# All projections of queries, keys and values moved into the stretch that holds the first group's maxima alone

**Profiler page.** The page is one execution under the profiler, slowest core; times in us unless marked ns, Lnnn a source line. Parts: engine busy times, 40 slices in busy tenths (PEclk is TensorE's granted clock), DMA queues, the critical chain, the costliest instruction groups (busy, mean ns, idle before and its releaser), DMA issues. The chain is left out here.

```text
span 1977.9 us, 41654 instructions
## 1 busy us (share of the span) xinstructions
PE 1749.3 (88%) x15692; PEld 760.2 (38%) x15692; DVE 1522.6 (77%) x2379; ACT 1389.9 (70%) x2725; POOL 647.7 (33%) x1012
## 2 busy tenths in 40 slices
PE   2699999999999998998484899999999999998994
PEld 1122233223223325897361222232233223237894
DVE  4989988998999973543555889989988999954444
ACT  1289988888888886443331589888888898885341
POOL 2021044064233304574020210242264043133663
PEclk8599999999999999999695799999999999999997
DMA  3222232211010004675102111011111010015675
GB/s 117 78 95 86 102 122 94 90 40 40 29 36 23 18 3 131 194 246 169 69 0 64 33 35 29 24 34 35 31 44 35 21 54 19 2 33 168 208 243 201
DMA packets 82965, 153.05 MB, mean 77 GB/s; under 512 B 19473, under 2 KB 46609, under 8 KB 82769
## 3 DMA queue, kind: packets, MB, share of 16 engines
q1 hardware_dynamic: 73680, 131.67, 21.0%
q0 software_dynamic: 9088, 18.76, 2.7%
HBM read 93.93 MB, written 56.44 MB: 76 GB/s over the span
## 5 line engine op out<-in xcount | busy, mean ns | idle before, releaser
L971 DVE TENSOR_REDUCE nmax<-ps 128x2 f32<-128x1024 f32 x1024 | 1192.1, 1216 | 133.4 <-PE ps L1514 132.1
L795 ACT ACTIVATE pbuf<-ps 128x512 f32<-128x512 f32 x2048 | 1107.4, 596 | 177.9 <-PE ps L1500 159.8
L1529 PE MATMUL ps<-pbuf,vst 128*32 128x256 f32 x8192 | 656.2, 393 | 18.2 <-ACT ct L773 18.2
L1514 PE MATMUL ps<-ks,qs 48*128 48x512 bf16 x2048 | 412.8, 398 | 76.2 <-DVE nmax L971 38.7
L1500 PE MATMUL ps<-qs,ks 51*128 51x512 bf16 x2048 | 413.4, 390 | 0.5
L1529 PEld LDWEIGHTS ps<-pbuf,vst 128*32 128x32 f32 x8192 | 163.6, 108 | 380.7 <-issue 243.3
L1500 PEld LDWEIGHTS ps<-qs,ks 51*128 51x128 bf16 x2048 | 104.2, 93 | 413.5 <-ACT pbuf L795 336.8
L534 POOL CAST nm<-negm 128x16 bf16<-128x16 f32 x64 | 13.1, 205 | 739.1 <-DVE negm L979 738.0
L844 ACT ACTIVATE mh<-ps,wt 128x256 f32<-128x256 f32 x312 | 126.1, 471 | 144.9 <-PE ps L1638 144.9
L640 POOL DMA_INDIRECT y_scratch<-ysb,goes x156 | 151.5, 971 | 82.9 <-DVE ysb L1295 46.9
L1514 PEld LDWEIGHTS ps<-ks,qs 48*128 48x128 bf16 x2048 | 101.2, 95 | 174.0 <-DVE nmax L971 106.5
(11 more groups left out here) (212 smaller groups left out, 1277.9 us busy)
## 6 DMA issues: line engine op xcount, KB each, us to landing
wt<-in_w SPq DMA_DIRECT2D x78, 578.0 KB, 4.0
rows_scratch<-wt SPq DMA_DIRECT2D x52, 417.5 KB, 4.5
part_scratch<-qkv SPq DMA_DIRECT2D x32, 384.0 KB, 2.6
ks<-part_scratch SPq DMA_DIRECT2D x384, 32.0 KB
qs<-part_scratch SPq DMA_DIRECT2D x384, 32.0 KB
xt<-rows_scratch SPq DMA_DIRECT2D x78, 130.0 KB
qkv<-y_scratch SPq DMA_DIRECT2D x16, 512.0 KB, 7.1
y_scratch<-ysb,goes POOLq DMA_INDIRECT x156
```

The source lines that it names most:

```text
L795: act.activation(pbuf[:, step % 3, u, :], ps[:, s_bank(i), :], ACT.Exp, scale=SCALE).then_inc(s_taken, 1)
L971: dve.tensor_reduce(nmax[:, half, kh, 4 * j + 2 * u:4 * j + 2 * u + 2], ps[:, bank:bank + 2, :], AX.X, ALU.max, negate=True).then_inc(max_ ...
L1514: last = mm(ps[:, bank + hb, :], qs[G % 3][rows, pair, first:first + P], ks[G % 3][rows, pair, kh * 512:kh * 512 + 512], start=True, stop= ...
L1529: last = mm(ps[32 * u:32 * u + 32, PV_BANK, cut], vst[G % 2][:, s % 8, u, :], pbuf[:, (G * 16 + s) % 3, u, cut], start=(s % 8 == 0 and par ...
```

**Starting point.**

| | us |
|---|---|
| median of 3 runs | 1980.2 (1978.25 to 1980.69) |
| the profiled execution, its own time | 1979.75 |
| span of its trace, first to last instruction | 1977.9 |
| busy: PE / DVE / ACT / POOL | 1749.3 / 1522.6 / 1389.9 / 647.7 |
| mean granted TensorE clock | 0.948 of full |

**Task.**

```python
x = x + 0.5 * ffn(layernorm(x))          # layer 0
x = x + retention(layernorm(x))
x = x + 0.5 * ffn(layernorm(x))          # layer 1

def ffn(x):
    h = layernorm(x) * g1 + b1
    q, k, v = h @ Wq, h @ Wk, h @ Wv     # 16 heads of 8
    ctx = softmax(q @ k.T / sqrt(8)) @ v
    x = x + ctx @ Wo
    m = layernorm(x) * g2 + b2
    probs = softmax(m @ Wg)              # 8 experts, the best 2 taken and weighed
    return x + sum of the 2 experts' gelu(m @ W1 + b1) @ W2 + b2, by their weights
```

**Modification.** All four jobs of chunks 2 to 7 move from groups 0 to 9 into iteration -1: those of chunks 2 and 3 ahead of the first pair of maxima, those of chunks 4 to 7 one per step from step 1 on, the last ("v" of chunk 7) in step 1 of group 0. Normalization of chunks 2 to 7 goes from POOL to ACT: two chunks behind the first projections, the others behind the "turn" of two chunks earlier. POOL's splits of chunks 2 to 5 come before the first half of group 0's maxima, those of 6 and 7 behind it; SP's writes of the parts stand in the same places. The values of batches 2 and 3 get room of their own in two weight buffers that are free during the attention (`values_of`), so ACT no longer waits for POOL before it writes them.

```diff
...
 LOADS = 2 * 2 * len(Q_PARTS)
 
 
-def chunk_of(g):
-
-    if g >= 0 and g // 4 < BATCH - 1 and g % 4 < 2:
-        return 2 * (g // 4 + 1) + g % 4
-    return None
-
-
 def asides(g):
 
     jobs = {}
-    c = chunk_of(g)
-    if c is not None:
-        jobs.update({1: ("turn", c), 5: ("k", c), 7: ("q", c), 9: ("v", c)})
-    if g >= 0:
-        jobs[3] = ("nm", g, 1)
-    if g + 1 < GROUPS:
-        jobs[12] = ("nm", g + 1, 0)
+
+    def put(s, *job):
+        jobs.setdefault(s, []).append(job)
+
     b, gi = mixed_batch(g), g % 4
     if b is not None and gi < 2:
-        c = 2 * b + gi
-        jobs.update({0: ("cx", c), 2: ("wo", c), 13: ("zt", c), 15: ("lg", c)})
+        put(0, "cx", 2 * b + gi)
+        put(2, "wo", 2 * b + gi)
+    if g >= 0:
+        put(3, "nm", g, 1)
+    if g + 1 < GROUPS:
+        put(12, "nm", g + 1, 0)
+    if b is not None and gi < 2:
+        put(13, "zt", 2 * b + gi)
+        put(15, "lg", 2 * b + gi)
     if b is not None and gi == 2:
-        jobs[13] = ("pre", b)
+        put(13, "pre", b)
     if g == GROUPS - 1:
-        jobs[1] = ("cnt",)
-        jobs[14] = ("cx", CHUNKS - 2)
+        put(1, "cnt")
+        put(14, "cx", CHUNKS - 2)
+    if g == -1:
+        for c in (2, 3):
+            for what in ("turn", "k", "q", "v"):
+                put(0, what, c)
+        for c in (4, 5, 6, 7):
+            for n, what in enumerate(("turn", "k", "q", "v")):
+                if 4 * c - 15 + n < 16:
+                    put(4 * c - 15 + n, what, c)
+    if g == 0:
+        put(1, "v", CHUNKS - 1)
     return jobs
 
 
...
             for s in range(16):
                 if g >= 0:
                     order += [(layer, "s", g, s, 0), (layer, "s", g, s, 1)]
-                if s in jobs:
-                    order.append((layer,) + jobs[s])
+                order += [(layer,) + job for job in jobs.get(s, ())]
                 if g >= 0:
                     order += [(layer, "s", g, s, 2), (layer, "s", g, s, 3)]
     return {key: i for i, key in enumerate(order)}
...
                                          for n in ("rzt", "rq", "rk", "rqd", "rv", "rkd"))
             ram = at_("ram", [P, 512])
         v_sb = qkv[:, 4096:6144].rearrange("p (b t n) -> p b t n", b=2, t=KT)
+        values_of = [v_sb[:, 0], v_sb[:, 1]] + [wt[i][:, 0:KT * D].rearrange("p (t n) -> p t n", t=KT) for i in (3, 4)]
         part_sb = [qkv[:, 6144 + 1536 * i:7680 + 1536 * i].bitcast(BF16).rearrange("p (a n) -> p a n", a=3)
                    for i in range(2)]
         raw = [qkv[:, 9216 + 512 * i:9728 + 512 * i] for i in range(2)]
...
                         load_stacks(layer, g + 2)
                     if g >= 0:
                         stack_max(layer, g, 1)
-                    if chunk_of(g) is not None:
-                        write_parts(layer, chunk_of(g))
+                    if g < 0:
+                        for c in range(2, 6):
+                            write_parts(layer, c)
                     if g + 1 < GROUPS:
                         stack_max(layer, g + 1, 0)
+                    if g < 0:
+                        for c in range(6, CHUNKS):
+                            write_parts(layer, c)
                     if layer == 0 and g < 7:
                         clear_rows(range(CLEARS * (g + 1) // 8, CLEARS * (g + 2) // 8))
 
...
                 if G >= 2:
                     pool.wait_ge(pv_done, 16 * (G - 1))
                 pool.tensor_copy(vst[G % 2][:, :, :, 0:DH],
-                                 v_sb[:, b % 2, :, gi * 32:gi * 32 + 32].rearrange("p t (h d) -> p t h d", h=GH)
+                                 values_of[b][:, :, gi * 32:gi * 32 + 32].rearrange("p t (h d) -> p t h d", h=GH)
                                  ).then_inc(vst_ready, 1)
 
             def split_max(layer, g, half):
...
                 chain.link(pool.tensor_tensor(r, a, col[:, 0], ALU.subtract))
                 chain.link(pool.tensor_copy(col[:, 1], r))
                 pool.tensor_tensor(col[:, 2], r, col[:, 1], ALU.subtract).then_inc(nm_ready, 1)
-
-            def normed(layer, c):
-
-                if c >= 2:
-                    pool.wait_ge(s_filled, S_SLOT[layer, "turn", c - 2] + 1)
-                for j in range(4):
-                    t = c * 4 + j
-                    last = pool.tensor_scalar(az[c % 2][:, j * D:(j + 1) * D], x[:, t * D:(t + 1) * D],
-                                              rstd2[:, t:t + 1], shift[:, t:t + 1], ALU.mult, ALU.add)
-                last.then_inc(az_ready, 1)
 
             def split_chunk(layer, c):
 
...
                         residual(layer, 2 * b + gi)
                     if b is not None and gi == 3:
                         scatter(layer, b, range(0, KT // 2))
-                    if chunk_of(g) is not None:
-                        split_chunk(layer, chunk_of(g))
+                    if g < 0:
+                        for c in range(2, 6):
+                            split_chunk(layer, c)
                     if g + 1 < GROUPS:
                         split_max(layer, g + 1, 0)
+                    if g < 0:
+                        for c in range(6, CHUNKS):
+                            split_chunk(layer, c)
                     if b is not None and gi < 2:
                         norm2(layer, 2 * b + gi)
                     if b is not None and gi == 2:
                         add_before(layer, b)
                     if b is not None and gi == 3:
                         scatter(layer, b, range(KT // 2, KT))
-                    if chunk_of(g + 1) is not None:
-                        normed(layer, chunk_of(g + 1))
 
             def retain():
                 def one(c, u):
...
 
             def normed(layer, c):
 
+                if c >= 2:
+                    act.wait_ge(s_filled, S_SLOT[layer, "turn", c - 2] + 1)
                 for j in range(4):
                     t = c * 4 + j
-                    last = act.activation(az[c][:, j * D:(j + 1) * D], x[:, t * D:(t + 1) * D], ACT.Identity,
+                    last = act.activation(az[c % 2][:, j * D:(j + 1) * D], x[:, t * D:(t + 1) * D], ACT.Identity,
                                           scale=rstd2[:, t:t + 1], bias=shift[:, t:t + 1])
                 last.then_inc(az_ready, 1)
 
...
                 if what == "turn":
                     act.activation(ah[job[1] % 2], bank, ACT.Identity, scale=cols[:, 0:1],
                                    bias=cols[:, 1:2]).then_inc(s_taken, 1)
+                    if 2 <= job[1] < CHUNKS - 2:
+                        normed(layer, job[1] + 2)
                 elif what in ("k", "q"):
                     a, c = "kq".index(what), job[1]
                     if layer or c:
...
                     act.activation(raw[a], bank, ACT.Copy).then_inc(s_taken, 1)
                 elif what == "v":
                     b, half = job[1] // 2, job[1] % 2
-                    if b >= 2:
-                        act.wait_ge(vst_ready, layer * GROUPS + 4 * (b - 1))
-                    act.activation(v_sb[:, b % 2, 4 * half:4 * half + 4, :],
+                    act.activation(values_of[b][:, 4 * half:4 * half + 4, :],
                                    bank.rearrange("p (t n) -> p t n", t=4), ACT.Copy).then_inc(s_taken, 1)
                 elif what == "cx":
                     act.activation(cxt[job[1] % 2], bank, ACT.Copy).then_inc(s_taken, 1)
...
                 for c in range(2):
                     for what in ("k", "q", "v"):
                         aside(layer, (what, c))
+                for c in (2, 3):
+                    normed(layer, c)
 
             def keep_context(layer, g, half):
 
...
                         if s == 2 and g % 4 == 2 and mixed_batch(g) is not None:
                             expo(layer, mixed_batch(g))
                         for u in range(GH):
-                            if u == 2 and s in jobs:
-                                aside(layer, jobs[s])
+                            if u == 2:
+                                for job in jobs.get(s, ()):
+                                    aside(layer, job)
                             if g < 0:
                                 continue
                             i = S_SLOT[layer, "s", g, s, u]
...
                         if g >= 0:
                             score(layer, g, s, 0)
                             score(layer, g, s, 1)
-                        if s in jobs:
-                            aside(layer, jobs[s])
+                        for job in jobs.get(s, ()):
+                            aside(layer, job)
                         if g + 1 < GROUPS:
                             top(layer, g + 1, s, 0)
                         weigh_late(layer, g, s, 0)
```

**Effect.** New time over old: 0.9833, so faster.

The changed kernel takes **1945.97 us** (median of 4 runs, 1944.82 to 1947.11) against 1980.45 us before (median of 4); the ratio is 0.9833 with a 95% interval of 0.982 to 0.9845. One of the four runs before took 6209.56 us and is not in the ratio; without it their median is 1980.2. That is 34 to 34.5 us less, in the predicted range (1931 to 1952), 5.7 us above the predicted 1940.3.

What follows compares the result with a forecast made beforehand. VectorE bounds groups without added work, PE those with it. Groups 41.1, layer 0's front -2.7, layer 1's group 0 +2.0, stretch -1.0 make 39.4 us off 1979.75: 1940.3 us, range 1931 to 1952.

Steps and rivals of the forecast that it cites:

- The 41.1 us of the groups: Groups 0, 1, 4, 5, 8 and 9 lose their chunks: 20.6 us a layer, 41.1 us in both, taken as firm.
- The chain on POOL: POOL's splits of 3.8 us each become the pace; chunks 2 to 5 run until 73.7, with 5.5 us for four writes.
- The table load: The exponential's table load comes behind chunk 7's query copy and is exposed: 1.28 us, first exponential at 85.8 instead of 82.31.
- the second half of the maxima: Group 0, layer 0: SP's queue lands it at 111.4, while PE asks at 105.7; in layer 1 just in time.
- the late exponential: Start of group 0: first exponential 3.5 us late, of which VectorE's backlog hides about one, leaving 2.5 us.
- the front: From a layer's first reduction to group 1's mark: layer 0 loses 2.7 us, layer 1 gains 2.0 less 1 us.
- The stretch: Group 0's maxima, with added projections: 0 to 10 us longer, 1 us taken in layer 1; denser work frees the clock.
- The stand: Layer 0, group 0, step 8: PE waits about 5.7 us for the second half of the maxima.
- the first rival: The front costs more: half clock through the stretch, slower writes, or the stand dropping the clock; 1946 to 1954, chance 0.16.
- The clock in layer 1's group 0: Half clock persisting into group 0 costs 2.1 us; half was taken, so the group gains 2.0 us instead of 3.1.
- The forecast's case: Total time around 1940.3 us, between 1935 and 1946, chance 0.62.
- The slower rival: POOL's splits slowed beside VectorE's reductions: at 5.5 us each the gain is lost, at 6 us 1992; chance 0.03.

Runs made afterwards that it cites:

- e7_maxima_first: Changed kernel with SP stacking the second half of group 0's maxima ahead of clears and group 2's stacks, and the exponential's table loaded early in the stretch: 1933.86 us.
- e2_clears_behind: Changed kernel with layer 0's six clears of the stretch issued behind the second half of group 0's maxima on SP's queue: 1944.06 us.
- e4_no_projection: Changed kernel without the projections, splits and normalization of chunks 2 to 7, leaving out that part of the computation: 1930.17 us.

**Why the prediction was right, and where it was off.**

**Right, by its own steps.** The 41.1 us of the groups were 41.0. The chain on POOL came as worked out: splits from 37.22 to 52.06 and from 59.47 to 74.30 (predicted 37 to 52.2 and 58.5 to 73.7).

```profile
37.22 0.61 POOL L375 CAST qkv<-qkv 128x512 bf16<-128x512 f32 x1 [5.96 <-ACT qkv L730]
...
50.91 1.15 POOL L378 TENSOR_TENSOR qkv<-qkv 128x512 bf16<-128x512 f32 x1
59.47 0.61 POOL L375 CAST qkv<-qkv 128x512 bf16<-128x512 f32 x1 [7.40 <-ACT ah L722]
...
73.15 1.15 POOL L378 TENSOR_TENSOR qkv<-qkv 128x512 bf16<-128x512 f32 x1
```

The gap between is the wait for the four writes. The row at 59.47 names ScalarE, but the copy of chunk 4's keys that POOL needs was over at 52.5; layer 1's rows name the writes, and there it is 1066.08 - 1059.94 = 6.1 us from their first issue, where I had taken 5.5 between bounds of 2.6 and 10.4:

```profile
1059.94 2.79 SPq L393 DMA_DIRECT2D part_scratch<-qkv  x4
...
1066.08 0.61 POOL L375 CAST qkv<-qkv 128x512 bf16<-128x512 f32 x1 [7.82 <-DMA part_scratch<-qkv]
```

The table load was exposed and the first exponential came at 86.45, predicted 85.8:

```profile
84.54 0.60 ACT L730 ACTIVATE qkv<-ps 128x512 f32<-128x512 f32 x1 [1.67 <-PE ps L1440]
85.16 1.28 ACT L803 ACT_TABLE_LOAD   x1
86.45 3.05 ACT L803 ACTIVATE pbuf<-ps 128x512 f32<-128x512 f32 x6
```

The exponential starts right behind the load's 1.28 us. The Trainium skill's 1.4 us of drain beside it ("ScalarE: Activation LUTs", What ACT_TABLE_LOAD costs) did not show; the row decides. The copy before it waited for PE in layer 0, as its row says: the query projection ended at 84.51, POOL's split of chunk 6 at 84.43. So both paths ended together there, and POOL's chain was not the last alone. And PE asked for the second half of the maxima at 106.0 (predicted 105.7), stood for it in layer 0 and not in layer 1.

Part of this agreement is luck. The forecast left the first mark at 84.5 and added 2.5 us behind it for the late exponential. The mark itself came at 88.58, 4.1 us late, and the exponential led it by 2.13 us, as before (2.19): in layer 0 that term came to nothing, swallowed by the longer stretch. From the mark PE needed 17.4 us to its question instead of 21.2. The two errors cancel to 0.3 us.

**Off: the front, by 8.3 us in both layers together.** Layer 0's front was to lose 2.7 us and lost 7.65; layer 1's was to gain 1.0 and lost 2.4.
- *The stretch.* I took 1 us, in layer 1 alone, of a bound of 0 to 10; it was 4.3 and 4.0. In layer 0 it stood in for the late exponential, as said; in layer 1 it was added. VectorE idles 2.6 us in the two spells at the half clock (0.99 + 1.64). The mechanism was as I had it; the price of a job was higher (2.07 us for a key projection at 49.82 and 1.13 at the full clock, where I had 1.7 and 0.94 from projections back to back). I expected the denser stretch to free itself of the half clock. The Trainium skill ("TensorE: Matmul & The Clock Gate", Part 1) says that activity releases the throttle. The trace agrees by half: the clock did rise in the stretch, at 54.70, which the kernel before never showed (0.50 from 46.40 to 95.95), and fell again at 71.76.
- *The stand.* 7.55 us instead of 5.7: the stacks behind the clears took 11.1 us to issue, not 9.8, and the way out of the maxima 1.7 instead of 1.4.
- *The clock behind the stand.* Half of group 0 took 23.9 us, from 113.55 to the mark at 137.43, where 21.3 had been reckoned; in e7_maxima_first, at the full clock, it took 21.3 (104.78 to 126.05). So behind PE's idle 7.55 us the half clock cost another 2.6 us. I had this in the first rival, not in the forecast.
- *The clock in layer 1's group 0.* I put in half of 2.1 us for it. The group took 43.97 us, close to the 43.4 reckoned, but not for the reckoned reasons. The first exponential came 1.5 us later against the first mark than before, not 2.5, and 13.7 us of the group ran at the half clock, with PE busy throughout and VectorE for 8.80 us only (row below). In e2_clears_behind, whose edit does not touch layer 1, the exponential came 3.1 us later against the mark, but only 6.2 us of the group were at the half clock, and it took 41.88: the clock weighed more than the exponential.

```profile
1095.76:1109.42 13.66, 13.66 (x70) 4.05 (x69) 8.80 (x8) 8.00 (x17) 5.07 (x10) 0.50 0.37 114
```

Against these 8.3 us stand 3.3 us of chance in the parts that the change doesn't touch; without them the time would have been about 1949 us, well inside the first rival. The forecast's case (1935 to 1946) and the rival in which the front costs more met at the measured time: the place and the mechanism were the forecast's, the price the rival's. The slower rival did not come: POOL's subtractions took 1.15 to 1.16 us beside VectorE's reductions, as before. (Its 1992 us for splits of 6 us should be 1993: 24 x 2.2 = 52.8 us on 1940.3.)

**What to carry to other kernels.**

Work that moves into an idle stretch can have to be paid for at the end of that stretch, as here, by whatever is queued behind it on the engines that only pass data on: follow each moved step down those queues as well. A transfer that the next stage waits for belongs ahead of prefetches and clears on its queue; here SP's order, with the early table, was worth 12 us more, a third of the 34.5 us that moving six chunks had brought. And when the executions of one kernel differ by several microseconds, read an experiment in the stretch that it changes, between two marks, and not in its total.

**What the runs showed of the hardware.**

VectorE's small combination of the two halves of the maxima, 0.16 us as a rule, took up to 1.08 us. In all 35 cases over 0.3 us in the nine traces (18 of them in the kernel before, the changed kernel and e7_maxima_first) POOL was in the middle of an instruction of a split, a subtraction of two tensors in 32 and a copy in 3, and VectorE's instruction ended 0.03 us behind POOL's. In e4_no_projection, which has no such split there, none was long. One pair, from the changed kernel:

```profile
67.55 1.16 POOL L376 TENSOR_TENSOR qkv<-qkv 128x512 f32<-128x512 f32 x1
67.67 1.07 DVE L987 TENSOR_TENSOR negm<-nmax 128x16 f32<-128x16 f32 x1
```

The Trainium skill ("SBUF — State Buffer", Terms) says that the two engines share a port pair which one holds for a whole instruction while the other blocks; the trace agrees, for a VectorE instruction with two inputs in SBUF. VectorE's reductions, which read PSUM, were never held (each took 1.17 to 1.23 us, beside the same splits or not). In layer 0's stretch the wait took 0.9 us of VectorE's time.

The other surprise was how readily the clock falls. It was at 0.50 behind the stand of 7.55 us (from 109.31 to 119.55), but also in the stretch behind idle times of PE of 3.3 and 1.7 us (from 47.87 to 54.70 and from 71.76 to 78.59), with PE busy 12.00 of 17.06 us between them, and in layer 1's group 0 behind one of 1.45 us. It fell once more at 88.83, for 3.4 us, when no single idle time of PE in the ten us before had been over 0.75 us. So the idle times stand ahead of the falls, but that they cause them is not shown.
